# Two-layer graph attention: the second layer's row sums added by ScalarE instead of VectorE

## What was changed

`add_up` loses VectorE's reduction of the four partial sums. A new step of ScalarE, `add_sums`, runs one activation (a copy in place over four columns, with an accumulated sum) for each of the unit's two tiles, behind the copy of the product in the middle of the unit. A new semaphore `summed` tells VectorE that `rsum` is there; `sums` now counts the reciprocals alone.

```diff
@@ add_up, on VectorE
-                v8 = (2 * u.j - 2) % 8
                 parity = ((u.j - 1) % 4) // 2
-                dve.wait_ge(s["exp"], u.at(8, 0))
-                nc.vector.tensor_reduce(rsum[:, h2, :], rs[:, v8:v8 + 2, :], AX.X, ALU.add).then_inc(s["sums"], 1)
-                dve.wait_ge(s["sums"], u.at(2, -1))
+                dve.wait_ge(s["summed"], u.at(2, 0))
                 nc.vector.reciprocal(rinv[:, h2, :], rsum[:, h2, :]).then_inc(s["sums"], 1)
-                dve.wait_ge(s["sums"], u.at(2, 0))
+                dve.wait_ge(s["sums"], u.at(1, 0))
@@ on ScalarE
+            def add_sums(u):
+
+                if not u.exists(-1):
+                    return
+                h2 = (u.j - 1) % 2
+                act.wait_ge(s["exp"], u.at(8, 0))
+                if u.exists(-3):
+                    act.wait_ge(s["added"], u.at(1, -2))
+                for sub in range(SUB):
+                    four = rs[:, (2 * u.j - 2) % 8 + sub, :]
+                    nc.scalar.activation(four, four, ACT.Copy, accum_out=rsum[:, h2, sub:sub + 1])\
+                        .then_inc(s["summed"], 1)
@@ body, on ScalarE
                     if b == 5:
                         copy_o(u)
+                        add_sums(u)
```

More of the change, by code:

```diff
@@ L880, in attend1 @@
         s = {n: sem("d_" + n) for n in (
-            "masked", "exp", "leaky", "turned", "evac", "pv", "o_copied", "o_turned", "added", "sums", "filled",
+            "masked", "exp", "leaky", "turned", "evac", "pv", "o_copied", "o_turned", "added", "sums", "summed", "filled",
             "made16", "passed_dve")}
```

## The program it belongs to

```python
def _L1_gnn_ref(node_matrix, adjacency_matrix, W, a):
    N, F, FP, K = (4096, 512, 64, 8)
    ALPHA = 0.2
    NEG_INF = -1e+16
    h = jnp.einsum('nf,kfp->knp', node_matrix, W)
    a_src = a[:, :FP, 0]
    a_dst = a[:, FP:, 0]
    f1 = jnp.einsum('knp,kp->kn', h, a_src)
    f2 = jnp.einsum('knp,kp->kn', h, a_dst)
    e = jax.nn.leaky_relu(f2[:, :, None] + f1[:, None, :], negative_slope=ALPHA)
    e = jnp.where(adjacency_matrix[None, :, :] > 0, e, NEG_INF)
    att = jax.nn.softmax(e, axis=-1)
    out = jnp.einsum('knm,kmp->knp', att, h)
    return jnp.transpose(out, (1, 0, 2)).reshape(N, K * FP)

# layer 1
h = jnp.maximum(_layernorm(x, axis=-1), 0.0)
x = x + _L1_gnn_ref(h, adj, L1_gnn_W, L1_gnn_a)
```

## Baseline

| | |
|---|---|
| median of 3 runs | 4856.4 us (4852.15 to 4859.56) |
| the profiled execution | 4858.52 us, span 4856.7 us |
| TensorE (PE) busy | 4713.8 us, 97% |
| VectorE (DVE) busy | 4586.6 us, 94% |
| ScalarE (ACT) busy | 3825.4 us, 79% |
| GpSimd (POOL) busy | 1220.7 us, 25%, none of it in the second layer |
| chain that ended last | PE 37%, issue 6%, ACT 3% |

### One profiled run, no edit

The page is one execution under the profiler, slowest core; times in us unless marked ns, Lnnn a source line. Parts: engine busy times, 40 slices in busy tenths (PEclk is TensorE's granted clock), DMA queues, the critical chain, the costliest instruction groups (busy, mean ns, idle before and its releaser), DMA issues. The chain is left out here.

```text
span 4856.7 us, 140557 instructions
## 1 busy us (share of the span) xinstructions
PE 4713.8 (97%) x46594; PEld 2728.5 (56%) x46594; DVE 4586.6 (94%) x5370; ACT 3825.4 (79%) x5894; POOL 1220.7 (25%) x5135
## 2 busy tenths in 40 slices
PE   6999999999999999999897999999999999999999
PEld 3444444444444444444445666666666666666666
DVE  8999999999999999999788999999999999999998
ACT  5888866666666666666527999999999999999998
POOL 2555555555555555555300000000000000000000
PEclk8999999999999999999998999999999999999999
DMA  8555543323333243232322212321124211232120
GB/s 332 175 184 181 179 117 80 71 67 86 98 74 77 65 97 89 68 83 65 118 95 104 78 58 77 128 76 69 58 78 136 77 59 63 82 128 78 58 76 26
DMA packets 257485, 474.80 MB, mean 98 GB/s; under 512 B 52064, under 2 KB 150880, under 8 KB 232848
## 3 DMA queue, kind: packets, MB, share of 16 engines
q1 hardware_dynamic: 257424, 474.07, 32.4%
HBM read 406.42 MB, written 67.57 MB: 98 GB/s over the span
## 5 line engine op out<-in xcount | busy, mean ns | idle before, releaser
L796 ACT ACTIVATE b_z<-b_z,b_nm 128x1024 f32<-128x1024 f32 x1024 | 1168.3, 1142 | 545.2 <-POOLq L605 544.1
L747 DVE CUSTOM_DVE_ANT_0 b_z<-b_s_ps,mask 128x1024 f32<-128x1024 f32 x1024 | 1206.0, 1214 | 156.4 <-PE b_s_ps L628 155.2
L1152 ACT ACTIVATE d_z<-d_z,d_mx 128x1024 f32<-128x1024 f32 x1024 | 1176.1, 1149 | 105.8 <-DVE d_mx L1102 105.8
L1172 ACT ACTIVATE d_pt<-d_t_ps 128x1024 f32<-128x1024 f32 x1024 | 1043.6, 1019 | 32.2 <-PE d_t_ps L1019 32.2
L1019 PE MATMUL d_t_ps<-ident,d_z 128*128 128x128 f32 x8192 | 1035.6, 277 | 33.9 <-ACT d_pt L1172 26.9
L628 PE MATMUL b_s_ps<-b_k,b_q 64*32 64x512 f32 x16384 | 1019.2, 598 | 11.3 <-DMA b_q<-queries 6.8
L1019 PEld LDWEIGHTS d_t_ps<-ident,d_z 128*128 128x128 f32 x8192 | 885.2, 141 | 240.3 <-issue 174.6
L1035 PE MATMUL d_o_ps<-d_pt,v 128*64 128x256 f32 x8192 | 997.7, 385 | 0.2 <-ACT d_pt L1172 0.2
L759 DVE STREAM_TRANSPOSE b_z<-b_z 128x1536 f32<-128x1536 f32 x512 | 908.3, 1774 | 5.0 <-ACT b_z L796 5.0
L1084 DVE SCALAR_TENSOR_TENSOR d_z<-d_f_low,f,d_f_bc 128x3072 f32<-128x3072 f32 x256 | 874.2, 3415 | 1.9 <-DMA d_f_low<-f 1.9
L1102 DVE CUSTOM_DVE_ANT_0 d_z<-d_z,mask,d_mx 128x3072 f32<-128x3072 f32 x256 | 873.6, 3413 | 0.2 <-DVE d_z L1084 0.2
(11 more groups left out here) (91 smaller groups left out, 3024.0 us busy)
## 6 DMA issues: line engine op xcount, KB each, us to landing
mask<-masks SPq DMA_DIRECT2D x128, 1024.0 KB, 6.7
mask<-masks SPq DMA_DIRECT2D x384, 256.0 KB, 6.8
b_adj<-in_adj SPq DMA_DIRECT2D x32, 2048.0 KB, 9.1
masks<-mask SPq DMA_DIRECT2D x128, 256.0 KB, 4.1
b_q<-queries SPq DMA_DIRECT2D x256, 64.0 KB, 2.5
d_f_bc<-f SPq DMA_DIRECT2D x8, 2048.0 KB, 7.1
d_f_low<-f SPq DMA_DIRECT2D x8, 1536.0 KB, 10.8
b_k<-in_keys SPq DMA_DIRECT2D x8, 1024.0 KB, 5.5
```

The lines of the kernel that those rows point to most:

```text
L747: nc.vector.tensor_tensor_reduce(out=z[:, sl, g, :], in0=s_ps[:, bank:bank + 2, :].rearrange("p b n -> p (b n)"), in1=mask[:, slot, g, :], ...
L796: nc.scalar.activation(z[:, sl, g, :], z[:, sl, g, :], ACT.Exp, bias=nm[:, sl, g:g + 1], accum_out=rs[:, sl, g:g + 1]).then_inc(s["exp"], 1)
L1152: nc.scalar.activation(zc, zc, ACT.Exp, bias=mx[:, v8, 1:2], scale=-1.0, accum_out=rs[:, v8, e:e + 1]).then_inc(s["exp"], 1)
L1172: nc.scalar.activation(pt[:, b % PT - 1:b % PT + 1, :], t_ps[:, b % 4 - 1:b % 4 + 1, :], ACT.Copy).then_inc(s["evac"], 1)
```

## Timing with the edit

Faster: a run takes 0.5% less time than it did.

The changed kernel took 4830.81 us (median of 5 runs, 4829.43 to 4832.88) against 4856.02 us before (4852.15 to 4859.56): ratio 0.995, 95% interval 0.9939 to 0.9961. It is 25.2 us faster, 0.197 us for each of the 128 units. The prediction said 4849 us, with a range of 4832 to 4870.

A forecast was written before the change was run, and what follows sets the result against it. The prediction took VectorE to set the 17.73 us unit before, and a ScalarE-TensorE loop after: 17.10 plus 0.6 is 17.70, perhaps 17.65 us, so 4 to 10 us less in all. It forecast 4849 us, range 4832 to 4870.

The forecast's parts named there:

- its removed work: Second layer, VectorE: without the 0.16 us sum, perhaps 0.19 with hand-over, VectorE alone would allow 17.54 us a unit, 24 us less.
- the size of ScalarE's additions: Second layer, ScalarE: two four-column activations with accumulator reads should cost 0.6 us a unit, 0.3 us fixed part each.
- ScalarE's spare time: Second layer, ScalarE: its wait for masked rows is 0.63 us a unit, and the two additions use it up.
- small gaps that close: Between TensorE and ScalarE: closing gaps perhaps bring the loop from 17.70 to 17.65 us a unit.
- which loop sets the time afterwards: Second layer: ScalarE's copies and TensorE's transposes set the unit's time, 17.10 us without the wait plus 0.6, 17.70 us.
- The strongest way to a slower kernel: ScalarE: each small activation with read costs 0.4 us; loop 17.90 us, kernel 4878 us; slower by over 0.2%: chance 0.26.

## Review

### Why the prediction's direction was right and its size too small

**The main cause.** In the second layer VectorE has no gaps: it was busy 498 of 500 us before, and a unit (one head, two tiles of rows) lasted as long as VectorE's instructions for it. The reduction held VectorE 0.19 us in each of 128 units, from its start at 3504.39 us to the start of the reciprocal at 3504.58 us. Without it the unit went from 17.73 to 17.53 us. The kernel took 25.2 us less, 0.197 us a unit. When the reciprocal was taken off VectorE too, another 22.8 us went (0.18 us a unit), with TensorE and ScalarE doing the same work: VectorE still set the time in the changed kernel.

**Right: VectorE sets the time before, and its removed work is worth about 24 us.** The prediction had that term, 17.54 us a unit. With the reduction kept on VectorE and the additions run on ScalarE on top, the kernel took 4856.3 us against 4855.9 us: the additions bring nothing by themselves and cost nothing.

**Wrong: the size of ScalarE's additions.** The prediction took 0.6 us a unit, 0.3 for each, by subtracting the 1024 columns from an exponential with its accumulator read (1.15 us) and calling the rest fixed. The trace after shows 0.38 us for both, and with four pairs instead of two the kernel grew by 95.2 us, 0.37 us a pair and unit, 0.19 an addition. The 0.3 us that a long exponential and its read leave over its columns isn't the price of a short one: the read of the short one starts 0.10 us after it, and the next instruction 0.09 us after that, though each record lasts 0.22 us. The records' lengths would have misled in the same direction: they sum to 0.87 us a unit.

The Trainium skill says in "Perfetto Trace Analysis", section "Optimizing Scalar/DVE Operations", that ScalarE has an overhead of about 93 ns for an instruction on SBUF, and that the profiled latency is about twice that, because the write-acknowledgement half overlaps with the next instruction. This case's trace agrees for the four-column activations and their reads: 0.09 to 0.10 us from start to start, records of 0.22 us. An estimate from that page for four instructions is 0.37 us.

**Wrong: ScalarE's spare time.** The prediction read it from the profile's idle time ahead of one exponential, 0.63 us. From start to start it was 0.82 us a unit. The copy ahead of the wait started at 3512.10 and the exponential at 3513.76, 1.66 us later, where the same step without a wait takes 0.90: that is 0.76. The copy itself started 0.15 us after the accumulator read ahead of it, where 0.09 is the step without a wait: that is 0.06 more. In the median of 90 units the copy is on time and its step to the exponential is 1.72 us, again 0.82 us to spare. When nothing waits, the last 0.10 to 0.13 us of each record overlap the next, so idle time between records understates what an engine has to spare. A loss of 0.06 us that stays inside the overlap doesn't show as idle time at all. The prediction had allowed 0.05 us for small gaps that close, which is about this piece.

**Wrong, as a result: which loop sets the time afterwards.** In one loop ScalarE copies TensorE's transposes and TensorE waits for the copies; the prediction let this loop take over at 17.65 to 17.70 us a unit. With the measured terms it is 17.73 - 0.82 = 16.91 us, plus 0.38, about 17.29 us, under VectorE's 17.53. The trace after shows the rest directly: 17.86 - 16.71 = 1.15 us from copy to exponential, 0.25 us over the 0.90. Either term put right alone would have been enough: 17.10 + 0.38 = 17.48 us, and 16.91 + 0.6 = 17.51 us, both lie under the 17.54 us that the prediction gave VectorE.

Three runs bear this out. With the sum left out on both engines the kernel took 4832.0 us, no less than the 4830.8 us with the additions on ScalarE. With a second, useless pair of additions (0.38 us a unit) the same terms give 16.91 + 0.76 = 17.67 us, and the trace has 17.67; the kernel took 4849.4 us, 17 to 20 us more than the changed kernel, by which of the runs beside it one compares. With four pairs (1.50 us at 0.375 a pair) they give 18.41 us, and the trace has 18.41. There every further addition showed in full, TensorE waited for ScalarE's copies (71.8 us in 1800) and VectorE for TensorE (77.6 us).

**The direction was no luck, but its margin was thin.** The forecast of a faster kernel stood on a loop 0.03 to 0.08 us under the 17.73 us of before. Both errors, the dear addition and the small spare time, made the gain look smaller, and neither could turn it round.

**The strongest way to a slower kernel** asked for 0.4 us for each small activation with its read; they take half of that. And by the measured slack even 0.4 would have given a loop of 16.91 + 0.8 = 17.71 us, still just under the 17.73 of before, and not 22 us more for the kernel. The range ended at 4870 us, below the 4878 us of this case.

**The reduction and its replacement are both small, and cost unlike amounts.** VectorE's reciprocal waited for the reduction, and the step from one to the other was 0.19 us for a record of 0.16. ScalarE's four instructions waited for nothing recent, and their steps were 0.09 to 0.10 us for records of 0.22. The price that counts is start to start in both cases. That the wait makes the difference was not tested: no run has the reduction without it.

**A view that could mislead.** After the change the chain that ended last lists PE with 44%, DVE with 0%, and 2% of issue. TensorE's busy time says the same: about 499.6 of 500 us, read from the run without the sum, which has the same unit of 17.53 us, against 499 for VectorE. (The trace of the changed kernel itself shows 493, because a part of its matmul records is missing.) Either view read alone says that TensorE sets the time. Taking 0.19 us a unit off VectorE made the kernel 22.8 us faster all the same, and TensorE then did the same work in 17.33 us a unit. So neither a full busy row of TensorE nor the chain was its limit. The next limit was close, though: in that run ScalarE had 0.05 us a unit left (0.95 us from copy to exponential, against 0.90), so a further step off VectorE should bring about 6 us, an estimate from 128 times that. It was not tried.

The Trainium skill's "Perfetto Trace Analysis", section "Identifying the Most-Contended Engine", judges VectorE and ScalarE by occupancy, and says that TensorE's busy share is not a good measure of how close it is to its roofline. The trace agrees: of VectorE and ScalarE, VectorE had the higher occupancy of the stretch (499 against 491 of 500 us) and was the one that paid, while TensorE's 499.6 us pointed wrong.

### What to carry to other kernels

When several engines are over 95% busy, work out each one's time for a unit from start to start without its waits, and the slack of an engine as the measured step minus the same step where nothing waits. Take it over many units, and look at the steps around the wait too. In this kernel the durations of the records overstated short instructions, and their idle times understated slack. Moving a short instruction off the fullest engine can pay in full if the receiving engine has that much start-to-start slack, here 0.38 us into 0.82 us. Price a short instruction by short instructions, not by the remainder of a long one.

### What was not expected of the hardware

Short ScalarE activations with an accumulator read follow each other every 0.19 us (0.22 us records each, eight in a row, in the run with four pairs), while an exponential of 1024 columns and its read leave 0.3 us over their columns. Why the long one has 0.1 us more is open: its read starts 1.04 us behind it, that is 0.2 us after some 0.82 us of columns (an estimate from copies of 256 and 1024 columns out of PSUM), against 0.10 us in the short one. The two differ in more than width: the exponential also takes a bias for each row from a tile in SBUF, and the additions take none. No run here took that apart.
